# Whole fp32 tokens on two row strips instead of split fp32r tokens, in a fused attention and expert kernel

**Profile.** One profiled execution on the slowest core, in us unless ns is written; L12 is line 12 of the kernel. 1 busy time (PEld: TensorE's weight loads), 2 busy tenths in 40 slices (PEclk: granted clock), 3 DMA queues, 4 the chain that ended last, 5 costly groups with the idle time before them and its releaser, 6 DMA issues.

```text
span 277.1 us, 4765 instructions; the slowest of 8 cores (267.9 to 277.1 us)
## 1 busy us (share of the span) xinstructions
PE 236.0 (85%) x1380; PEld 164.1 (59%) x1380; DVE 194.5 (70%) x478; ACT 169.8 (61%) x388; POOL 113.9 (41%) x228
## 2 busy tenths in 40 slices
PE   3788277958978989789889999969998999999875
PEld 3677275846455865555556667555675766765541
...
GB/s 125 278 304 324 123 1 0 2 0 1 0 2 0 2 0 1 5 154 125 232 117 265 146 163 222 153 222 162 220 197 177 231 218 120 272 239 93 276 269 64
...
## 3 DMA queue, kind: packets, MB, share of 16 engines
...
## 4 chain that ended last, share of the span: by engine, by line
PE 24%; DMA 19%; DVE 16%; issue 16%; POOL 14%; ACT 7%; SPq 2%; DVEq 0%; POOLq 0%; ACTq 0%
DMA prob<-rows 10%; DMA early<-rows 5%; POOL rstd L1443 4%; DMA poolm<-in_k_pool 4%; DVE negmax L1088 3%; PE ps L703 3%; POOL uts L1450 3%; DVE early L977 3%; PE ps L601 3%; DVE prob L1426 3%; PE ps L530 3%; PE ps L537 2%; PE ps L576 2%; PE ps L1202 2%; PE ps L1255 2%
## 5 line engine op out<-in xcount | busy, mean ns | idle before, releaser
L1333 ACT ACTIVATE ps<-ps,b 128x448 f32<-128x448 f32 x112 | 63.2, 602 | 8.0 <-PE ps L1255 7.8
L1255 PE MATMUL ps<-us,w1h 128*128 128x448 f32 x112 | 44.8, 400 | 8.7 <-DVE prob L1426 7.9
L1277 PE MATMUL ps<-prob,w 128*64 128x448 f32 x224 | 48.5, 552 | 0.0
L1255 PE MATMUL ps<-us,w1l 128*128 128x448 f32 x112 | 40.9, 365 | 0.0
L1426 DVE TENSOR_TENSOR prob<-ps,prob 128x448 f32<-128x448 f32 x56 | 33.3, 618 | 10.0 <-ACT ps L1333 3.8
L1426 DVE TENSOR_TENSOR prob<-ps,early 128x448 f32<-128x448 f32 x56 | 33.1, 617 | 4.6 <-DMA early<-rows 2.7
L1255 PEld LDWEIGHTS ps<-us,w1h 128*128 128x128 f32 x112 | 21.0, 188 | 25.9 <-issue 24.3
L576 PE MATMUL ps<-center,xp 128*112 128x128 f32 x112 | 19.9, 344 | 15.1 <-DVE xn L1040 10.6
L1450 POOL TENSOR_TENSOR uts<-sq,uts 112x512 fp32r<-112x512 f32 x14 | 18.3, 1310 | 22.8 <-ACT uts L1306 22.8
L576 PEld LDWEIGHTS ps<-center,xp 128*112 128x112 f32 x112 | 17.8, 234 | 16.4 <-issue 11.7
L892 ACT ACTIVATE prob<-ps 119x512 f32<-119x512 f32 (+1 forms) x32 | 17.6, 596 | 13.0 <-PE ps L537 12.9
...
## 6 DMA issues: line engine op xcount, KB each, us to landing
...
```

Of the source, the lines that this page charges most:

```text
L1255: i = pe.matmul(bank(P_Z[u % 4], 128, CHUNK), w[:, 128 * e:128 * e + 128], us[:, c % RING, b, :], start=(w is w1h), stop=(w is w1l))
L1277: pe.matmul(ps[C * b:C * b + C, P_Y, 0:CHUNK], w2[:, e, :], hidc[:, u % HIDC, :], start=False, stop=(e == EPAIRS - 1), skip_group_check=Tr ...
L1333: act.activation(z, z, ACT.Gelu, bias=b1[:, u // 2:u // 2 + 1]).then_inc(hid_ready, 1)
```

**Timings so far.**

| | before |
|---|---|
| time, 3 runs | 275.11 us (274.36 to 275.82) |
| profiled execution: span of its slowest core, core 1 | 277.1 us |
| spans of the eight cores | 267.9 to 277.1 us |
| PE, DVE, ACT, POOL busy | 236.0, 194.5, 169.8, 113.9 us |
| first layer L1255, busy | 44.8 (w1h) and 40.9 (w1l) us |
| second layer L1277, busy | 48.5 us |
| GELU L1333, busy | 63.2 us |
| weigh L1426, busy | 33.3 and 33.1 us |

**Reference program.**

```python
def _moe(tokens, router_w, w1, b1, w2, b2):          # D = 64, 8 experts, top 2
    logits = tokens @ router_w.T
    rw, re = jax.lax.top_k(softmax(logits), 2); rw = rw / rw.sum(-1, keepdims=True)
    combine = zeros((N, E)).at[arange(N)[:, None], re].set(rw)
    out = tokens
    for e in range(E):
        h = gelu(tokens @ w1[e] + b1[e])
        out = out + combine[:, e:e + 1] * (h @ w2[e] + b2[e])
    return out

x = x + conv_attention(layernorm_channels(x))
t = to_tokens(x)
t = t + _moe(layernorm(t), ...)                      # _moe returns tokens + experts
```

**Change tried.** Tokens stay whole in fp32: `us` holds 128 rows, 64 channels of each image. The first layer is one fp32 matmul for each unit, on rows 0 to 63 for one image and 64 to 127 for the other. GpSimd adds the tokens to `xp` instead of the `stack` matmuls. b2 is one fp32 matmul over 16 rows, taken from `exact`; the fp32r copy `shares` is gone, and the shares are made by one GpSimd operation instead of five. The shares are stored with one transfer for a chunk instead of two, and the preparation of w1 is one copy. The orders of all engines are new lists; the end of the stage has lists of its own (`TAIL_*`).

```diff
 def back_to_channels(c):
-    after(pe, ul_ready, c + 1)
-    after(pe, ut_ready, 2 * c + 2)
-    for b, o in ((0, P_FA), (1, P_FB)):
-        for j in range(TILES):
-            i = pe.transpose(bank(o, 128, TILE, TILE * j), uts[:, j, b, :].bitcast(F32), eye[0:TILE, 0:TILE])
-        i.then_inc(utr_ready, 1)
+    for j in range(TILES):
+        after(pe, ut_ready, 2 * c + j // 2 + 1)
+        i = pe.transpose(bank(P_FA, 128, TILE, TILE * j), ut[:, j, :, :].rearrange("p b c -> p (b c)"),
+                         eye[0:TILE, 0:TILE])
+    i.then_inc(utr_ready, 1)

-def first_layer(c, u):
+def first_layer(c, e):
...
-    for w in (w1h, w1l):
-        i = pe.matmul(bank(P_Z[u % 4], 128, CHUNK), w[:, 128 * e:128 * e + 128], us[:, c % RING, b, :],
-                      start=(w is w1h), stop=(w is w1l))
-    i.then_inc(z_ready, 1)
+    for b in range(2):
+        u, r = 2 * e + b, slice(C * b, C * b + C)
+        after(pe, hidc_ready, UNITS * c + u - 3)
+        pe.matmul(bank(P_Z[u % 4], 128, CHUNK), w1[r, 128 * e:128 * e + 128], us[r, c % RING, :],
+                  start=True, stop=True).then_inc(z_ready, 1)

 def open_sum(c):
-    for b in range(2):
-        pe.matmul(bank(P_Y, 128, CHUNK), stack[:, b, :], us[:, c % RING, b, :],
-                  start=(b == 0), stop=False, skip_group_check=True)
-    after(pe, shares_ready, c + 1)
-    pe.matmul(bank(P_Y, 128, CHUNK), b2s[:, :], shares[:, c % RING, :], start=False, stop=False,
+    after(pe, exact_ready, c + 1)
+    pe.matmul(bank(P_Y, 128, CHUNK), b2[:, :], exact[:, c % RING, :], start=True, stop=False,
               skip_group_check=True)

 def shares_out(c):
-    act.activation(exact[rows, c % 2, :], ps[rows, P_FC, 0:CHUNK], ACT.Copy).then_inc(exact_ready, 1)
-    act.activation(shares[:, c % RING, :], bank(P_FC, 128, CHUNK), ACT.Copy).then_inc(shares_ready, 1)
+    act.activation(exact[:, c % RING, :], bank(P_FC, 2 * EXPERTS, CHUNK), ACT.Copy).then_inc(exact_ready, 1)

-def high_part(c):
-    act.activation(uts[:, :, :, 0:C]..., ut[:, :, :, :]..., ACT.Copy).then_inc(uh_ready, 1)
-def low_part(c):
-    pool.tensor_tensor(uts[:, :, :, C:2 * C]..., ut[:, :, :, :]..., uts[:, :, :, 0:C]..., ALU.subtract)
+def add_tokens(c):
+    after(pool, us_ready, c + 1)
+    pool.tensor_tensor(xp[:, p, at], xp[:, p, at], us[:, c % RING, :], ALU.add).then_inc(added_ready, 1)

 def expert_shares(c):
-    # five adds and subtractions: whole, then high and low parts of each
+    pool.tensor_tensor(share[:, :, :].rearrange("p j (e b) -> p j b e", b=2), each[0], each[1],
+                       ALU.add).then_inc(share_ready, 1)

 BODY_PE = [
-    ("second", 1, 3), ("centre2", 4), ("first", 2, 2), ("first", 2, 3), ("first", 2, 4), ("rows", 3), ("open", 2),
-    ("first", 2, 5), ("first", 2, 6), ("resize", 5), ("first", 2, 7), ("second", 2, 0), ("second", 2, 1),
-    ("first", 3, 0), ("first", 3, 1), ("back", 4), ("second", 2, 2),
+    ("second", 1, 3), ("centre2", 4), ("first", 2, 1), ("rows", 3), ("open", 2), ("first", 2, 2), ("second", 2, 0),
+    ("first", 2, 3), ("second", 2, 1), ("first", 3, 0), ("back", 4), ("resize", 5), ("second", 2, 2),
 ]
```

More of the change, by code:

```diff
@@ L63 @@
 ENTRY = 2
+LAST = 8
 ALL = PAIRS * CHUNKS
@@ L157 @@
[L157 to L166, removed]
@@ L167 @@
-    ("open", 3), ("second", 3, 0), ("second", 3, 1), ("first", 3, 6), ("first", 3, 7), ("resize", 6), ("first", 4, 0),
-    ("first", 4, 1), ("back", 5), ("second", 3, 2),
+    ("center", 0, 0), ("center", 0, 1), ("center", 0, 2), ("center", 0, 3), ("center", 0, 4), ("normalize", 0, 0),
+    ("center", 0, 5), ("normalize", 0, 1), ("center", 0, 6), ("normalize", 0, 2), ("normalize", 0, 3),
+    ("normalize", 0, 4), ("normalize", 0, 5), ("center", 1, 0), ("normalize", 0, 6), ("center", 1, 1),
+    ("center", 1, 2), ("center", 1, 3), ("center", 1, 4), ("center", 1, 5), ("normalize", 1, 0), ("gcen", 0),
@@ new lines @@
+    ("gvar", 0), ("normalize", 1, 1), ("center", 1, 6), ("normalize", 1, 2), ("proj", 0), ("normalize", 1, 3),
+    ("value", 0), ("sel", 0, 0), ("normalize", 1, 4), ("normalize", 1, 5), ("score", 0, 0, 0), ("score", 0, 0, 1),
+    ("normalize", 1, 6), ("score", 0, 0, 2), ("score", 0, 0, 3), ("score", 0, 0, 4), ("score", 0, 0, 5), ("sel", 0, 1),
+    ("score", 0, 0, 6), ("score", 0, 0, 7), ("score", 0, 1, 0), ("shift", 0, 0), ("score", 0, 1, 1),
+    ("score", 0, 1, 2), ("score", 0, 1, 3), ("exp", 0, 0, 0), ("exp", 0, 0, 1), ("score", 0, 1, 4), ("exp", 0, 0, 2),
@@ new lines @@
+    ("sel", 1, 1), ("score", 1, 0, 5), ("router", 0, 0), ("score", 1, 0, 6), ("score", 1, 0, 7), ("score", 1, 1, 0),
+    ("shift", 1, 0), ("oproj", 0), ("score", 1, 1, 1), ("exp", 1, 0, 0), ("score", 1, 1, 2), ("exp", 1, 0, 1),
+    ("score", 1, 1, 3), ("resize", 0), ("score", 1, 1, 4), ("score", 1, 1, 5), ("exp", 1, 0, 2), ("exp", 1, 0, 3),
+    ("score", 1, 1, 6), ("score", 1, 1, 7), ("exp", 1, 0, 4), ("exp", 1, 0, 5), ("centre2", 0), ("shift", 1, 1),
+    ("exp", 1, 0, 6), ("exp", 1, 0, 7), ("exp", 1, 1, 0), ("exp", 1, 1, 1), ("exp", 1, 1, 2), ("resize", 1),
@@ new lines @@
+    ("pv", 1, 0, 0), ("exp", 1, 1, 3), ("exp", 1, 1, 4), ("back", 0), ("exp", 1, 1, 5), ("exp", 1, 1, 6), ("rows", 0),
+    ("pv", 1, 0, 1), ("centre2", 1), ("exp", 1, 1, 7), ("resize", 2), ("open", 0), ("pv", 1, 1, 0), ("pv", 1, 1, 1),
+    ("first", 0, 0), ("first", 0, 1), ("back", 1), ("rows", 1), ("centre2", 2), ("first", 0, 2), ("second", 0, 0),
+    ("resize", 3), ("second", 0, 1), ("first", 0, 3), ("second", 0, 2), ("back", 2), ("first", 1, 0), ("centre2", 3),
+    ("second", 0, 3), ("first", 1, 1), ("rows", 2), ("first", 1, 2), ("open", 1), ("first", 1, 3), ("second", 1, 0),
@@ new lines @@
+    ("second", 1, 1), ("back", 3), ("oproj", 1), ("first", 2, 0), ("resize", 4), ("first", 2, 1), ("centre2", 4),
+    ("first", 2, 2), ("rows", 3), ("second", 1, 2), ("second", 1, 3), ("resize", 5), ("first", 2, 3), ("first", 3, 0),
+    ("open", 2), ("second", 2, 0), ("second", 2, 1), ("back", 4), ("second", 2, 2), ("second", 2, 3), ("centre2", 5),
+    ("first", 3, 1), ("rows", 4), ("first", 3, 2), ("open", 3), ("second", 3, 0), ("second", 3, 1), ("first", 3, 3),
+    ("resize", 6), ("first", 4, 0), ("second", 3, 2), ("back", 5),
@@ L186 @@
[L186 to L195, removed]
@@ L196 @@
-    ("gelu", 3, 0), ("tokens", 4, 0), ("tokens", 4, 1), ("tanh", 4), ("pair", 4), ("gelu", 3, 1),
+    ("sq", 0, 0), ("stat", 0, 0), ("sq", 0, 1), ("stat", 0, 1), ("sq", 0, 2), ("stat", 0, 2), ("sq", 0, 3),
+    ("sq", 0, 4), ("stat", 0, 3), ("stat", 0, 4), ("sq", 0, 5), ("sq", 0, 6), ("stat", 0, 5), ("stat", 0, 6),
+    ("sq", 1, 0), ("evac", 0), ("small_plane", 0, 0), ("plane", 0, 0), ("plane", 0, 1), ("stat", 1, 0), ("sq", 1, 1),
+    ("sq", 1, 2), ("small_plane", 0, 1), ("small_plane", 0, 2), ("plane", 0, 2), ("plane", 0, 3), ("plane", 0, 4),
@@ new lines @@
+    ("plane", 1, 6), ("prob", 0, 0, 0), ("plane", 1, 7), ("prob", 0, 0, 1), ("prob", 0, 0, 2), ("prob", 0, 0, 3),
+    ("plane", 1, 8), ("prob", 0, 0, 4), ("prob", 0, 0, 5), ("gsq", 1), ("prob", 0, 0, 6), ("prob", 0, 0, 7),
+    ("grs", 1), ("prob", 0, 1, 0), ("prob", 0, 1, 1), ("osum", 0, 0), ("prob", 0, 1, 2), ("prob", 0, 1, 3),
+    ("split", 1), ("prob", 0, 1, 4), ("val", 1), ("prob", 0, 1, 5), ("prob", 0, 1, 6), ("qk", 1, 0), ("prob", 0, 1, 7),
+    ("recip", 0, 0), ("osum", 0, 1), ("qk", 1, 1), ("recip", 0, 1), ("prob", 1, 0, 0), ("prob", 1, 0, 1),
@@ new lines @@
+    ("prob", 1, 0, 2), ("prob", 1, 0, 3), ("prob", 1, 0, 4), ("prob", 1, 0, 5), ("square2", 0), ("prob", 1, 0, 6),
+    ("prob", 1, 0, 7), ("prob", 1, 1, 0), ("prob", 1, 1, 1), ("prob", 1, 1, 2), ("share_exp", 0), ("prob", 1, 1, 3),
+    ("prob", 1, 1, 4), ("tokens", 0), ("shares", 0), ("prob", 1, 1, 5), ("osum", 1, 0), ("prob", 1, 1, 6),
+    ("square2", 1), ("prob", 1, 1, 7), ("gelu_table", 0, 0), ("osum", 1, 1), ("tanh", 1), ("pair", 1), ("gelu", 0, 0),
+    ("gelu", 0, 1), ("tokens", 1), ("gelu", 0, 2), ("gelu", 0, 3), ("shares", 1), ("square2", 2), ("gelu", 0, 4),
@@ new lines @@
+    ("gelu", 0, 5), ("gelu", 0, 6), ("gelu", 0, 7), ("tokens", 2), ("gelu", 1, 0), ("gelu", 1, 1), ("square2", 3),
+    ("tanh", 2), ("pair", 2), ("gelu", 1, 2), ("shares", 2), ("gelu", 1, 3), ("gelu", 1, 4), ("gelu", 1, 5),
+    ("gelu", 1, 6), ("gelu", 1, 7), ("tokens", 3), ("tanh", 3), ("gelu", 2, 0), ("gelu", 2, 1), ("pair", 3),
+    ("gelu", 2, 2), ("square2", 4), ("gelu", 2, 3), ("shares", 3), ("gelu", 2, 4), ("gelu", 2, 5), ("gelu", 2, 6),
+    ("gelu", 2, 7), ("gelu", 3, 0), ("gelu", 3, 1), ("tokens", 4), ("tanh", 4), ("pair", 4), ("square2", 5),
@@ L197 @@
+    ("gelu", 3, 2), ("shares", 4), ("gelu", 3, 3), ("gelu", 3, 4), ("gelu", 3, 5), ("gelu", 3, 6), ("gelu", 3, 7),
+    ("gelu", 4, 0), ("tokens", 5), ("tanh", 5), ("pair", 5), ("gelu", 4, 1), ("square2", 6),
 ]
 ORDER_DVE = [
-    ("ssq", 0, 0), ("ssq", 0, 1), ("xn", 0, 0), ("xn", 0, 1), ("ssq", 0, 2), ("xn", 0, 2), ("ssq", 0, 3),
```

(125 more changed lines are left out.)

226 lines of the change are left out of this document (77 added, 149 removed).

**Estimate beforehand.** The prediction took TensorE in the expert stage as the bound and summed 275.1 us + 1.5 (stage) - 3.5 (entry) - 1.5 (end) = 271.6 us. It predicted 271.5 us, range 263 to 280, with 0.33 for slower.

**Outcome.** Change in run time: +5.2%.

The changed kernel takes 289.63 us (median of 4 runs, 287.6 to 289.89) against 275.47 us (274.36 to 277.49) for the kernel before on the same chip: ratio 1.0524, 95% interval 1.0459 to 1.0589, so 14.2 us slower. The profiled execution has spans of 274.2 to 287.7 us.

A forecast was written before the change was run, and what follows sets the result against it.

The forecast's parts named there:

- the expert stage: Fourteen chunks of about 10.24 us that set the end; forecast +0.1 us a chunk, +1.5 us over the stage.
- the entry: Time before the first chunk's last add; forecast 3.5 us shorter, with no term for the clock.
- That TensorE binds the expert stage: Expert stage: TensorE busy for all 10.24 us of a chunk, against VectorE 9.07, ScalarE 7.78 and GpSimd 5.57.
- back-transposes: Expert stage, TensorE: from eight (0.93 us) to four a chunk, -0.47 us.
- That row strips overlap: First layer on TensorE: a pair costs 0.86 us if strips overlap; no overlap, 3.4 us a chunk, under 5%.
- changes of the kind of matmul: TensorE, up to seven a chunk, partly hidden: +0.25 us; paid in full 0.7 us, +6 us, about 277.5 us.
- the residual add: Tokens added to `xp` on GpSimd, about 1.2 us; claimed to fit into GpSimd's slack.
- first layer, four pairs: Expert stage, TensorE: a pair goes from 0.82 to 0.86 us, +0.16 us a chunk.
- opening the sum: Expert stage, TensorE: three fp32r records become one fp32 matmul, +0.2 us a chunk.
- The shorter path: Token path as the stage fills: loses ScalarE's high part (0.64 us) and GpSimd's subtraction (1.31 us); entry -3.5 us.
- The end, 1.5 us sooner: End of the kernel: -1.5 us, as weights come sooner.

**Why the prediction was wrong.**

It forecast 271.5 us, in a range of 263 to 280, and the kernel took 289.6. In what follows the expert stage is the time from the first chunk's last add to the fourteenth's, a period is one chunk of it in the repeated order at full clock, and the entry is what lies before the first chunk's last add. Two causes, of similar size, were missed: the expert stage got 8.0 us longer, where +1.5 was forecast, and the entry, forecast 3.5 us shorter, got longer on most cores, as TensorE's clock stayed at half speed until about 130 us.

- **That TensorE binds the expert stage: right before the change, and to within 0.2 us a period after it.** Before, its matmuls follow each other without a wait for all 10.24 us. Afterwards its own sum is 10.82 of 11.04 us. In the rest, two back-transposes wait for VectorE's second scaling step, so there VectorE binds too.
- **That row strips overlap: right.** Four fp32 records on two strips take 0.95 us, two records of one lone matmul 0.94 us.
- **The failed step for TensorE: changes of the kind of matmul (whole array, row strips, column halves) were put at 0.25 us a period, "partly hidden".** With all its terms the prediction added up to about +0.1 us a period. TensorE's own sum rose by 0.58 us, from 10.24 to 10.82, measured where nothing else held it: with the residual add shortened, the period was 10.82 us. By parts, each counted from the end of the matmuls before it to its own end (core 1 before, core 0 of the kernel with the short add), the change is:

  | part of a period | before | after | forecast without changes of kind |
  |---|---|---|---|
  | first layer, four pairs | 3.46 us | 3.80 | +0.16 |
  | second layer, four pairs | 3.30 | 3.45 | 0 |
  | shares' rows | 0.39 | 0.48 | 0 |
  | opening the sum | 0.62 | 0.94 | +0.2 |
  | back-transposes | 0.76 | 0.53 | -0.47 |
  | resize | 0.54 | 0.43 | 0 |

  Centring stayed at 1.17 us. The forecast column comes to -0.11 us, while the sum rose by 0.58: 0.69 us are left, where 0.25 was allowed for changes of kind. Of it 0.56 us is changes of kind: 0.18 in the first layer, 0.15 in the second, 0.09 in the shares' rows, and 0.14 in the back-transposes, which took 0.53 us behind a strip pair and 0.39 behind a first layer on the whole array. The rest is size. The forecast for the transposes halved 0.93 us, the time from the first start to the last end, which reaches 0.17 us into the matmuls before them, so halving had less to give. The opening cost 0.32 us more instead of 0.2, and the resize 0.11 less. The prediction also took 0.82 us for each pair of the first layer before; the one right behind a second layer took 1.02, so that the four made 3.46 and not 3.28.

  What standing alone costs can be read off directly. A pair on strips between other kinds takes 0.95 us, but a second pair right behind it adds only 0.75, less than the 0.82 of the four fp32r records that it replaces. For the second layer it is 0.90 alone and 0.75 more for a second pair. So the fp32 strips are not dear by themselves; 0.20 us at each of four lone visits is. With the first layer back in fp32r on the whole array, in the new order, its four visits took 3.85 us, because three of them stood right behind a matmul of another kind (1.01 us each) and only one behind the whole-array centring (0.82). The Trainium skill, "TensorEngine Tiling (Array Packing)", Key Properties, says that changing the tiling mode drains the engine; the rows agree, 1.01 against 0.82 us for the same four records.
- **The failed step for GpSimd: the residual add (tokens added to `xp`) "fits into GpSimd's slack".** It fits GpSimd, but it stalls VectorE. In the routing, where VectorE picks the top experts, a step of 0.22 us that meets the add took 1.12 us. Another, now beside GpSimd's power step of 1.65 us, took 0.56 instead of 0.22 us. VectorE's busy time went from 9.07 to 10.12 us. With the add cut to 8 of 448 columns both steps took 0.22 us again, VectorE was busy for 8.98 us, and the period fell from 11.04 to 10.82 us (the whole kernel 286.7 us instead of 289.6). It also held the period at 11.05 us when the first layer was put back on the whole array, since with the add relieved as well the period was 10.60 us and the time 281.3 us. With b2 in fp32r the period stayed at 11.03 us, and the stalled step stood in the chain that ended last; that kernel was not run with a short add. The Trainium skill, "SBUF — State Buffer", in "SBUF: two separate sides", says that a VectorE operation with two SBUF inputs and a GpSimd operation that reads SBUF take turns, and the later one waits for the whole of the earlier. For the add the trace agrees: the stalled step has two SBUF inputs, starts 0.09 us after the add and ends 0.08 us after it. For the power step it agrees in part only: the VectorE step beside it was held up, yet ended 0.40 us before the power step did, and the measurement decides.
- **The failed step for the entry: nothing was said of the clock.** The shorter path did what was forecast where the clock behaved. On the three cores where it rose at 112 to 115 us, the first chunk ended at 133.5 us in the mean, against 138.2 before, 4.7 us earlier; with the new functions in the old orders it was 135.8 us over all eight cores. On the other five it stayed at half speed to 130 us or a little more, and the first chunk ended at 143.4 us. These five set the time. The windows of such a core, core 5, and of core 2 of the same execution:

```profile
core 5: us, PE busy (x) PEld busy (x) DVE busy (x) ACT busy (x) POOL busy (x), PEclk, DMA share, GB/s
110.00:120.00 10.00, 10.00 (x59) 5.45 (x59) 3.53 (x14) 4.94 (x11) 3.52 (x7) 0.50 0.02 5
120.00:130.00 10.00, 9.19 (x45) 4.02 (x46) 4.47 (x16) 3.48 (x7) 3.13 (x7) 0.50 0.42 139
```

```profile
core 2: us, PE busy (x) PEld busy (x) DVE busy (x) ACT busy (x) POOL busy (x), PEclk, DMA share, GB/s
110.00:120.00 10.00, 9.19 (x75) 4.95 (x68) 5.05 (x18) 6.39 (x13) 3.12 (x7) 0.88 0.43 157
120.00:130.00 10.00, 9.66 (x51) 4.55 (x49) 8.83 (x25) 6.03 (x12) 2.95 (x3) 1.00 0.43 135
```

  Over four runs, 21 of 32 cores of the changed kernel had a mean clock of 0.868 or less, and these took 285.4 us in the mean, the other eleven 277.6. In the profiled executions the stretch at 0.50 after 80 us lasted 17.0 to 30.6 us on all 24 cores of three kernels with the old orders, one of them with all the new functions. In five kernels with the new orders it lasted 40.8 to 47.8 us on 30 of 40 cores. So the new orders bring it, shown by that comparison; which of the moved steps does is open, as the orders were not tried apart. The Trainium skill, "TensorE: Matmul & The Clock Gate", Part 1, says that "the default state is throttled, and activity releases the throttle". By busy time this trace shows otherwise: from 110 to 120 us core 5 was busy for 10.00 of 10 us at the 1.2 GHz level.
- **The end, 1.5 us sooner since weights come sooner: not seen in the time.** The chain's share of DMA fell from 19% to 4%, but TensorE took that place. The last three chunks, in lists of their own, took 27.9 us against 26.2.

The main cause of the measured outcome, then: more than half of the 14.2 us is the expert stage, 131.4 to 139.4 us, by more changes of kind on TensorE and the stalled VectorE steps; the rest goes to the clock at the entry. On the five cores with the long stretch, against the mean core of the kernel before, the entry is 5.2 us and the stage 8.3 us longer, together 13.5. When the stage was relieved of 5.4 of its 8.0 us (134.0 us, with the first layer on the full array and a short add), the kernel still took 1.016 (1.0055 to 1.0265) of the time before, with 17 of 24 cores at the low clock. Of the 2.6 us that stayed, 2.0 lie in the first three chunks after the first add; why is open. Keeping the old orders did not help: the new functions in them took 291.9 us, and the strips alone in the kernel before, both units issued at once, 296.6 us. With the new functions the new orders are the better ones for the stage (139.4 against 147.8 us) and the worse ones for the clock.
